# Attention on two images per core: x's splits spread out, a buffer swap, and a new order at the end

### Which function is being tuned?

```python
B, C, H, W = x.shape          # 16, 512, 32, 32
S, d_k = H * W, C // 8        # 1024 tokens, 8 heads of 64
xr = x.reshape(B, C, S).transpose(0, 2, 1)
qkv = (xr @ w_qkv + b_qkv).reshape(B, S, 8, 3 * d_k)
q, k, v = jnp.split(qkv, 3, axis=-1)
attn = jnp.einsum('bihd,bjhd->bijh', q, k) * d_k ** -0.5
attn = jax.nn.softmax(attn, axis=2)
out = jnp.einsum('bijh,bjhd->bihd', attn, v).reshape(B, S, C)
out = (out @ w_proj + b_proj).transpose(0, 2, 1).reshape(B, C, H, W)
return out + x
```

### What was edited?

x's first half of the second image is now split into `os_hl`, and the first image's attention output into the first half of `x_h` and `x_l`. As `os_hl` held the split weights of heads 6 and 7, these are stored and loaded back into `wq_pair`, and heads 0 and 1, which stood there, are stored and loaded back too (`WQ_BACK`). The blocks of x are loaded in units 31 to 47 and split in units 35 to 51. After the bodies VectorE makes the low part of block (0, 3) ahead of the reciprocal, TensorE's order differs, and the last tile is done in two parts of 256 columns, each with its own store.

```diff
-    X_SPLIT = {44 + c: c for c in range(CHUNKS)}
-    X_LOAD = {c + (40 if c < XRING else 42): c for c in range(CHUNKS)}
+    WQ_BACK = {28: (6, 4), 36: (7, 4), 43: (0, 14), 51: (1, 16)}
+    X_SPLIT = {35: 0, 37: 1, 42: 2, 45: 3, 47: 4, 48: 5, 49: 6, 51: 7}
+    X_LOAD = {31: 0, 33: 1, 38: 2, 41: 3, 43: 4, 44: 5, 46: 6, 47: 7}
...
-    W_STORE = {2: 1, 4: 2, 12: 3}
+    W_STORE = {2: 1, 4: 2, 20: 0}
...
-    WP_LOAD = {15: 0, 19: 1, 23: 2, 27: 3}
+    WP_LOAD = {15: 0, 19: 1, 23: 2, 31: 3}
...
-        os_h, os_l = os_hl[:, 0], os_hl[:, 1]
+
+        def x_part(b, j, k, lo, hi):
+
+            return os_hl[:, j, k, lo:hi] if b % 2 and lo < HALF else xs[j][:, k, lo:hi]
...
+        os_h, os_l = (t[:, :, 0:HALF] for t in xs)
...
+        PARTS = [slice(i * HALF // 2, (i + 1) * HALF // 2) for i in range(2)]
+        part_banks = [st[0][:, PARTS[0]], s1[:, PARTS[0]]]
...
-                    if U == 20 and B.first:
+                    if U == 11 and B.first:
                         store_wv()
+                    if U == 27 and B.first:
+                        store_wqk(3)
+                    if U in WQ_BACK and B.first:
+                        head, done = WQ_BACK[U]
+                        sp.wait_ge(wqk_stored[0], 16)
+                        sp.wait_ge(wqk_stored[3], 16)
+                        sp.wait_ge(qk_done, done)
+                        load_wq(head)
...
-            for g in range(8):
+            for g in range(7):
                 sp.wait_ge(out_ready, 8 * (BATCH - 1) + g + 1)
                 sp.dma_start(tile_of(out, BATCH - 1, g), res_last[g]).then_inc(stored[g % 2], 16)
+            for i, part in enumerate(PARTS):
+                sp.wait_ge(out_ready, 8 * BATCH + i)
+                sp.dma_start(tile_of(out, BATCH - 1, 7)[:, part], res_last[7][:, part]).then_inc(stored[1], 16)
...
+            def last_part(i, terms):
+                m = 7 % KT
+                at = slice(HALF + i * HALF // 2, HALF + (i + 1) * HALF // 2)
+                return product(part_banks[i], lambda i, k: wp[i][:, k, m * P:(m + 1) * P],
+                               lambda j, k: xs[j][:, k, at], terms)
...
             for g in range(KT):
                 out_last(g, rest).then_inc(prod_done, 1)
             out_last(6, DONE)
+            pe.wait_ge(recip_done, HALVES * BATCH)
+            last_part(0, DONE)
+            pe.wait_ge(out_ready, 8 * (BATCH - 1) + 1)
+            last_part(1, DONE)
             pe.wait_ge(last_low, 8)
-            out_last(4, rest).then_inc(prod_done, 1)
-            pe.wait_ge(recip_done, HALVES * BATCH)
-            out_last(7, DONE)
-            for g in (5, 6, 7):
+            for g in (4, 5, 6):
                 out_last(g, rest).then_inc(prod_done, 1)
+            for i in range(2):
+                last_part(i, rest).then_inc(prod_done, 1)
...
+            low_last(0, KT - 1, len(OS_LAST) + 1)
             dve.wait_ge(st_done, SLOTS * BATCH + 1)
             nc.vector.reciprocal(rinv[rows, 1, :], st[0][rows, :]).then_inc(recip_done, 1)
-            for n in range(NH):
-                low_last(n, KT - 1, len(OS_LAST) + 1 + n)
-            for g in range(8):
+            for g in range(7):
+                if g == KT - 1:
+                    low_last(1, KT - 1, len(OS_LAST) + 2)
                 dve.wait_ge(prod_done, 8 * (BATCH - 1) + g + 1)
...
+            dve.wait_ge(last_loaded[7], 16)
+            for i, part in enumerate(PARTS):
+                dve.wait_ge(prod_done, 8 * BATCH + i)
+                nc.vector.scalar_tensor_tensor(out=res_last[7][:, part], in0=part_banks[i], scalar=bp[:, KT - 1:KT],
+                                               in1=res_last[7][:, part], op0=ALU.add, op1=ALU.add
+                                               ).then_inc(out_ready, 1)
```

More of the change, by code:

```diff
@@ L162, in attention_kernel, with x_half @@
         os_hl = sb("os_hl", [P, 2, KT, HALF], f32r)
-        os_h, os_l = os_hl[:, 0], os_hl[:, 1]
+        def x_part(b, j, k, lo, hi):
+            return os_hl[:, j, k, lo:hi] if b % 2 and lo < HALF else xs[j][:, k, lo:hi]
+        def x_half(b, j, k, n):
+            return x_part(b, j, k, n * HALF, (n + 1) * HALF)
+        os_h, os_l = (t[:, :, 0:HALF] for t in xs)
         ring_all = sb("ring_all", [P, XRING, HALF])
@@ L352, in store_wqk @@
             def store_wqk(j):
-                sp.wait_ge(wqk_low[j], 2 if j == 3 else 1)
+                sp.wait_ge(wqk_low[j], 2 if j in (0, 3) else 1)
                 sp.dma_start(wq_d[2 * j:2 * j + 2].rearrange("h p s k c -> p h (s k c)"),
@@ L495, in _ @@
                 load_res_last(g)
-            for g in range(8):
+            for g in range(7):
                 sp.wait_ge(out_ready, 8 * (BATCH - 1) + g + 1)
                 sp.dma_start(tile_of(out, BATCH - 1, g), res_last[g]).then_inc(stored[g % 2], 16)
+            for i, part in enumerate(PARTS):
+                sp.wait_ge(out_ready, 8 * BATCH + i)
+                sp.dma_start(tile_of(out, BATCH - 1, 7)[:, part], res_last[7][:, part]).then_inc(stored[1], 16)
             for i in range(2):
-                sp.wait_ge(stored[i], 16 * KT * BATCH + 16)
+                sp.wait_ge(stored[i], 16 * KT * BATCH + 16 + 16 * i)
         @block.tensor
@@ L511, in project_qk @@
             def project_qk(bank, b, head, n, terms):
-                weights = wq[head % 2] if b or head % HEADS < 2 else qk_split[head // 2][:, head % 2]
-                return product(bank[:], lambda i, k: weights[:, i, k, :], lambda j, k: xs[j][:, k, cols(n)], terms)
+                weights = wq[head % 2] if b or head < 2 or head >= 6 else qk_split[head // 2][:, head % 2]
+                return product(bank[:], lambda i, k: weights[:, i, k, :],
+                               lambda j, k: x_half(b + head // HEADS, j, k, n), terms)
             def project_out(bank, g, terms):
@@ L517, in project_out, with project_v @@
                 return product(bank[:], lambda i, k: wp[i][:, k, m * P:(m + 1) * P],
-                               lambda j, k: os_hl[:, j, k, :], terms)
-            def project_v(bank, pair, weights, terms):
+                               lambda j, k: (os_h, os_l)[j][:, k, :], terms)
+            def project_v(bank, b, pair, weights, terms):
                 for tile, e in (divmod(term, NT) for term in terms):
@@ L523, in project_v @@
                     at = (2 * pair + tile) * P
-                    mm = nc.tensor.matmul(bank[:, tile * 4 * D:(tile + 1) * 4 * D], xs[j][:, k, at:at + P],
+                    mm = nc.tensor.matmul(bank[:, tile * 4 * D:(tile + 1) * 4 * D], x_part(b, j, k, at, at + P),
                                           weights[:, i, k, :], start=e == 0, stop=e == NT - 1)
@@ L530, in out_last @@
                 return product(out_banks[g], lambda i, k: wp[i][:, k, m * P:(m + 1) * P],
-                               lambda j, k: xs[j][:, k, cols(n)], terms)
+                               lambda j, k: x_half(BATCH - 1, j, k, n), terms)
+            def last_part(i, terms):
[3 more added lines that the diff above has]
+                               lambda j, k: xs[j][:, k, at], terms)
             def first_scores(head, it, bank):
@@ L561, in first_v @@
             def first_v(pair):
-                project_v(v_banks[pair], pair, wv, range(2 * NT)).then_inc(v_done, 1)
+                project_v(v_banks[pair], 0, pair, wv, range(2 * NT)).then_inc(v_done, 1)
             def early_scores(it):
@@ L667, in body @@
                         if e == 0:
[L668 to L671, removed]
+                            if B.first and head < 6:
+                                pe.wait_ge(wqk_low[head // 2], 1)
+                            elif B.first:
+                                pe.wait_ge(wq_loaded[head % 2], 16 * (head // 2 - 2))
+                            else:
+                                pe.wait_ge(wq_loaded[head % 2], 16 * (head // 2 + 2))
                             if head == HEADS:
@@ L687, in body @@
                                 pe.wait_ge(x_low[j], 2)
-                        mm = project_v(ps_g, i % 4, weights, range(e * 2 * NT // span, (e + 1) * 2 * NT // span))
+                        mm = project_v(ps_g, b + i // 8, i % 4, weights, range(e * 2 * NT // span, (e + 1) * 2 * NT // span))
                         if e == span - 1:
@@ L774, in high_last, with split_x @@
                 act.wait_ge(norm_done, 8 * (BATCH - 1) + 2 * k + n + 1)
-                nc.scalar.activation(xs[0][:, k, cols(n)], o[:, k, cols(n)], ACT.Identity, bias=bv[:, k:k + 1],
+                nc.scalar.activation(x_half(BATCH - 1, 0, k, n), o[:, k, cols(n)], ACT.Identity, bias=bv[:, k:k + 1],
                                      scale=1.0).then_inc(last_high, 1)
-            def split_x(c, src):
-                nc.scalar.activation(xs[0][:, c % KT, cols(c // KT)], src, ACT.Copy).then_inc(x_high, 1)
+            def split_x(b, c, src):
+                nc.scalar.activation(x_half(b, 0, c % KT, c // KT), src, ACT.Copy).then_inc(x_high, 1)
```

(29 more changed lines are left out.)

### What did one profiled run look like?

How to read it: one execution, slowest core, us unless ns; L and a number is a source line. 1 busy time by engine, 2 the same in 40 slices (tenths; PEclk the granted TensorE clock), 3 DMA queues, 4 the chain that set the end, 5 groups by cost and what they waited for, 6 DMA issues and landing times.

```text
span 509.2 us, 7660 instructions; the slowest of 8 cores (507.9 to 509.2 us)
## 1 busy us (share of the span) xinstructions
PE 495.7 (97%) x2322; PEld 402.6 (79%) x2322; DVE 433.6 (85%) x580; ACT 373.5 (73%) x702; POOL 371.3 (73%) x294
## 2 busy tenths in 40 slices
PE   6998999999999999999999999999999999999997
PEld 5796768888888776888888888888888888777775
DVE  2568998989899999999889978889988998999864
ACT  4526977788787889877878667777777878888830
POOL 4437886879767889889677776687766886799850
PEclk9999999999999999999999999999999999999999
DMA  8458453736151383605255461635224262732225
GB/s 217 148 130 182 138 130 94 151 112 146 42 125 21 81 141 97 139 15 117 61 126 134 141 152 43 141 79 125 64 63 110 68 141 40 159 109 64 61 54 166
DMA packets 48567, 55.05 MB, mean 108 GB/s; under 512 B 28911, under 2 KB 30959, under 8 KB 48270
## 3 DMA queue, kind: packets, MB, share of 16 engines
q1 hardware_dynamic: 48526, 54.55, 44.5%
HBM read 20.91 MB, written 8.52 MB: 58 GB/s over the span
## 4 chain that ended last, share of the span: by engine, by line
PE 86%; DVE 6%; issue 3%; DMA 3%; ACT 1%; POOL 0%; SPq 0%; DVEq 0%; ACTq 0%
PE ps_g L508 19%; PE s L535 10%; PE ps_o L555 10%; PE ps_o L557 10%; PE st_all L640 10%; PE st_all L642 10%; PE ps_g L524 7%; DVE acc L926 2%; PE st_all L508 2%; PE st_all L541 1%; DMA s<-sum_d 1%; PE st_all L542 1%; PE ps_o L524 1%; PE acc L524 1%; DMA ring_all<-x_in 1%
## 5 line engine op out<-in xcount | busy, mean ns | idle before, releaser
L1127 POOL TENSOR_TENSOR p_hl<-p,p_hl 128x512 fp32r<-128x512 f32 x256 | 326.7, 1297 | 104.3 <-ACT p_hl L838 104.2
L835 ACT ACTIVATE p<-st_all 128x512 f32<-128x512 f32 x256 | 154.3, 603 | 80.2 <-PE st_all L642 67.2
L929 DVE TENSOR_REDUCE nm<-s 128x1 fp32r<-128x1024 f32 x126 | 153.5, 1218 | 27.1 <-PE s L535 26.8
L926 DVE TENSOR_TENSOR acc<-acc,p 128x512 f32<-128x512 f32 x224 | 155.0, 692 | 8.8 <-ACT p_hl L838 1.9
L838 ACT ACTIVATE p_hl<-st_all 128x512 fp32r<-128x512 f32 x256 | 155.3, 607 | 0.0
L555 PE MATMUL ps_o<-p_hl,v_hl 128*128 128x512 f32 x256 | 100.6, 393 | 0.6 <-POOL p_hl L1127 0.5
L640 PE MATMUL st_all<-q,k 128*128 128x512 f32 x256 | 99.9, 390 | 0.6 <-issue 0.6
L557 PE MATMUL ps_o<-p_hl,v_hl 128*128 128x512 f32 x256 | 100.1, 391 | 0.0
L642 PE MATMUL st_all<-q,k 128*128 128x512 f32 x256 | 99.9, 390 | 0.0
L535 PE MATMUL s<-k,q 128*128 128x512 f32 x248 | 77.7, 395 | 2.3 <-DVE nm L929 2.0
L555 PEld LDWEIGHTS ps_o<-p_hl,v_hl 128*128 128x128 f32 x256 | 48.1, 188 | 16.1 <-issue 3.6
(11 more groups left out here) (154 smaller groups left out, 653.1 us busy)
## 6 DMA issues: line engine op xcount, KB each, us to landing
k<-qk_h SPq DMA_DIRECT2D x32, 256.0 KB, 4.1
ring_all<-x_in SPq DMA_DIRECT2D x16, 256.0 KB, 4.9
q<-qk_h SPq DMA_DIRECT2D x16, 256.0 KB, 3.8
q<-qk_l SPq DMA_DIRECT2D x16, 256.0 KB, 4.8
k<-qk_l SPq DMA_DIRECT2D x16, 256.0 KB, 5.1
q<-q SPq DMA_DIRECT2D x31, 128.0 KB, 5.1
rinv<-rinv_d SPq DMA_DIRECT2D x31, 128.0 KB, 3.0
wq_pair<-wq_d SPq DMA_DIRECT2D x6, 512.0 KB, 5.4
```

The lines of the kernel that those rows point to most:

```text
L835: nc.scalar.activation(p[:, to, :], st[slot % RING][:], ACT.Exp, scale=SCALE)
L926: nc.vector.tensor_tensor(acc[:], acc[:], probs, ALU.add).then_inc(acc_done, 1)
L929: nc.vector.tensor_reduce(nm[:, it:it + 1], bank, AXX, ALU.max, negate=True).then_inc(max_done, 1)
L1127: nc.gpsimd.tensor_tensor(p_l[:, to, :], p[:, to, :], p_h[:, to, :].bitcast(f32), ALU.subtract).then_inc(pl_done, 1)
```

### How fast was the old version?

| | |
|---|---|
| time, median of 3 runs | 511.77 us |
| time of the profiled execution | 511.18 us |
| its span, slowest core | 509.2 us (507.9 to 509.2) |
| TensorE (PE) busy | 495.7 us, 97% |
| VectorE (DVE) busy | 433.6 us, 85% |
| ScalarE (ACT) busy | 373.5 us, 73% |
| GpSimd (POOL) busy | 371.3 us, 73% |
| chain that ended last | PE 86%, DVE 6%, issue 3%, DMA 3%, ACT 1% |
| DMA | 55.05 MB, mean 108 GB/s |
| stores of weights, 1024 KB each | 4.2 to 6.1 us to landing |
| last two tiles' stores, 256 KB each | 2.5 us to landing |
| granted TensorE clock | 0.999 to 1.000 on all cores |

### What did the forecast say?

The prediction took TensorE, busy 97% of the span, to bound the kernel. The middle's 1.1 us and the end's 1.7 us sum to 2.8 us, from 511.8 to 509.0 us, range 507.4 to 511.0.

### Did it help?

The kernel now needs 0.51% less time.

The changed kernel takes 509.02 us (median of 6 runs, lowest 508.57) against 512.1 us for the kernel before in the same runs. The ratio is 0.9949, 95% interval 0.9934 to 0.9964, so 2.6 us are gone (0.0051 x 512; by the interval 1.8 to 3.4 us). One execution in six of either kernel here was disturbed and took 574 us; the ratios leave such executions out, and without them the medians are 508.89 and 511.77 us, 2.9 us apart and inside that interval.

The account below looks back on a forecast made before the run.

Parts of the forecast that it names:

- What bounds the kernel: Whole kernel: TensorE, busy 97% of the span, bounds it; the change can only bring back what TensorE idles.
- The middle: Units 35 to 51: spreading the splits removes the 0.4 us wait and part of the 1.2 us wait, 1.1 us together.
- the price of the two waits: Around units 46 to 48: TensorE waits 1.2 us for a maximum and 0.4 us for the low part of x.
- Whose crowd it was: Units 46 to 48: two splits of x crowd VectorE beside the maxima and sums, so TensorE waits.
- The end: After the bodies: the new order and the last tile in two parts together give 1.7 us.
- The term for TensorE's idle time: At the long reciprocal: block (0, 3) comes first, so TensorE's 0.92 us idle, about 1.1 us against its pace, goes.
- The order of the events: At the end: reciprocal ends 1.2 us later, about 496.1; its second consumer is met at about 499.4, before 501.5.
- The half tiles: Last tile: 24 half-width matmuls cost nothing; last VectorE operation from 0.75 to about 0.4 us, last store some 0.3 us less.
- The way to no gain: Units 35 to 45: newly loaded GpSimd and VectorE run late and cost 2 to 3 us, which gives 511.5 us.

### Why was the prediction right, and where its terms were off?

The forecast was 509.0 us, 2.8 us less than before; measured were 509.02 us and 2.6 us. That they agree so closely is luck: two terms missed in opposite directions.

The main cause of the gain is that TensorE, which bounds the kernel, no longer waits at three known places: 1.55 us come from spreading the splits of x over units 35 to 51, and 0.95 us from the end, where a new order gives 1.20 us and the split last tile takes 0.25 us back. The stretches below are medians over the eight cores of one profiled execution of each kernel; the end is the stretch from the start of the last maximum to the end of VectorE's last operation.

**What bounds the kernel.** The prediction said that TensorE bounds it and that the change can only bring back idle time. TensorE was busy for 495.7 us before and after, and its waits of 1.2 us for a maximum, 0.4 us for x's low part and 0.9 us at the end are gone. This held.

**The middle, forecast 1.1 us, measured 1.55 us.** In the kernel before, VectorE subtracts two low parts of x in units 46 and 47 beside the maxima and sums, falls behind, and TensorE waits for it. With the buffers swapped but the splits put back in the old units, the 16 units around them took 56.22 us, as before, and with the new units 54.67 us. So the spacing of the splits is the cause; the swap and the 3 MB of stores and reloads have no part of their own in the median over the cores. On four of 48 cores the same stretch was 0.1 to 1 us longer with them, three times with TensorE waiting for a load, so a price on single cores is not excluded.

The term that was mis-sized is the price of the two waits. The prediction took their idle time, 1.2 + 0.4 = 1.6 us, though at the end of the kernel it counted a wait against TensorE's pace. TensorE's rows at the two waits, before:

```profile
200.75 0.39 PE L642 MATMUL st_all<-q,k 128*128 128x512 f32 x1
202.33 0.73 PE L535 MATMUL s<-k,q 128*128 128x512 f32 x2 [1.20 <-DVE nm L929]
...
203.60 0.40 PE L557 MATMUL ps_o<-p_hl,v_hl 128*128 128x512 f32 x1
204.38 0.35 PE L524 MATMUL ps_g<-wv,x_h 128*128 128x256 f32 x1 [0.39 <-DVE x_l L1028]
```

Matmuls of 512 columns start 0.227 us apart here, so the two waits cost (1.58 - 0.23) + (0.78 - 0.23) = 1.9 us on this core, the slowest, and 2.0 us on the others. The prediction then took off 0.5 us because units 45 and 49 now hold a split beside the close of a half, and GpSimd one beside a normalisation in unit 35. The waits list is empty from 150 to 230 us after the change, but the list leaves out idle time under 0.15 us, and TensorE's rows show two new hold-ups, 0.22 us in front of plain scores and 0.19 us in front of a projection:

```profile
200.08 0.39 PE L671 MATMUL st_all<-q,k 128*128 128x512 f32 x1
200.53 0.73 PE L564 MATMUL s<-k,q 128*128 128x512 f32 x2
...
209.79 0.39 PE L586 MATMUL ps_o<-p_hl,v_hl 128*128 128x512 f32 x1
210.21 0.98 PE L530 MATMUL ps_g<-os_hl,wq_pair 128*128 128x512 f32 x3
```

So there was something to take off, about 0.4 us, and 1.9 - 0.4 = 1.5 us is near the 1.55 us that the stretch shows. That these hold-ups come from the units that the prediction named is not shown. Added up over these 16 units, what TensorE's matmuls lost against their pace fell from 2.9 us (2.92 to 2.94 on the cores) to 1.4 us (1.33 to 1.41).

**Whose crowd it was.** The prediction named VectorE. With blocks 0 and 1 alone moved early the stretch took 55.72 us: 0.50 us of the gain comes with the two blocks whose low parts are GpSimd's, 1.05 us with the other six. Part of what VectorE spent there was waiting for GpSimd. VectorE's and GpSimd's timelines of the kernel before:

```profile
198.39 1.50 DVE L1028 TENSOR_TENSOR x_l<-ring_all,x_h 128x512 fp32r<-128x512 f32 x1
202.80 1.44 DVE L1028 TENSOR_TENSOR x_l<-ring_all,x_h 128x512 fp32r<-128x512 f32 x1
```

```profile
196.79 2.54 POOL L1127 TENSOR_TENSOR p_hl<-p,p_hl 128x512 fp32r<-128x512 f32 x2
199.61 4.08 POOL L1127 TENSOR_TENSOR p_hl<-p,p_hl 128x512 fp32r<-128x512 f32 x3 [0.27 <-ACT p_hl L838]
```

The subtraction takes 0.69 us where it doesn't meet GpSimd, but 1.50 and 1.44 us here, and each ends 0.55 us after a GpSimd instruction does (196.79 + 2.54 = 199.33 and 199.89; 199.61 + 4.08 = 203.69 and 204.24). The other seven cores show the same 0.55 us. The two subtractions cost VectorE 2.9 us, not 2 x 0.69 = 1.4 us. The Trainium skill, "SBUF — State Buffer", section "SBUF: two separate sides", states that a VectorE instruction with two inputs in SBUF and a GpSimd instruction that reads SBUF take turns: the one that starts first keeps the shared port for its whole instruction, and the other is blocked. The trace agrees, 1.50 us against 0.69 us. How much of the 1.55 us hangs on it was not tried; it is not all, as in the changed kernel the subtraction for block 2 still takes 1.54 us and TensorE doesn't wait for it.

**The end, forecast 1.7 us, measured 0.95 us.** The term for TensorE's idle time was right: 1.1 us forecast, and 1.20 us measured with the new order and the last tile whole (37.67 against 36.47 us from the last maximum to VectorE's last operation). Putting the one low-part instruction back behind the reciprocal lost 1.2 us (37.92 against 36.72 us), so that instruction is the cause; whether it would be enough with TensorE's old order was not tried. The order of the events was also as forecast: the reciprocal ends 1.0 to 1.7 us later against the last maximum, TensorE never waits for it, and the low part that hangs on it is done 2.3 us before TensorE needs it (497.40 against 499.71 us; the forecast had 499.4 against 501.5 us).

**The half tiles, forecast a gain of 0.65 us, measured a loss of 0.25 us.** This step failed, in three terms.

- The matmuls of half width were called no cost. They take 24 x 0.12 = 2.88 us against 12 x 0.227 = 2.72 us, and TensorE's last matmul starts 0.28 us later than with the whole tile (9.57 against 9.29 us, counted from the first matmul that comes behind the wait of before).
- VectorE's last operation was to take 0.4 us instead of 0.75 us. It takes 0.48 us, and it doesn't start when its matmuls are done: TensorE delivers the two halves 0.36 us apart, while VectorE is still busy with tile 6 and then needs 0.39 us for a half. From the start of TensorE's last matmul to the end of VectorE's last operation it is 1.14 us with half tiles and 1.18 us with a whole one, 0.04 us gained and not 0.35 us.
- The last store was to land 0.3 us sooner, a figure for which the prediction had no row. From VectorE's last operation to the end of the span it is 3.1 us before, with the half tiles and with the whole tile.

**The way to no gain** that the prediction feared was late low parts of the probabilities or late maxima in units 35 to 45, at 2 to 3 us. In the changed kernel no matmul in these units starts more than 0.25 us behind its pace.

### What carries over to other kernels?

Helper work that crowds one engine for two or three units can cost the bounding engine although the average shows room (VectorE is busy 85%); move it to units with slack, and free the buffer for that if transfers have room, which was worth 1.55 us here. Price a wait by the distance of the matmuls' starts and not by the idle time: 1.9 us against 1.6 us here. In a tail, look for a short instruction queued behind a long one that it doesn't need: it was one line for 1.2 us. Splitting the last tile pays only if the engine behind keeps up and the store gets shorter; here neither was so, and it cost 0.25 us.

### What did the hardware show that was not expected?

- The same subtraction of 128 x 512 elements took 0.68 to 1.69 us on VectorE, depending on whether a GpSimd instruction was under way. A profile shows this as a longer instruction, with no idle time and nobody waited for. What is held are instructions with both inputs in SBUF. In the kernel before, over all cores, the subtraction from x's ring took 1.09 to 1.69 us when it started with more than 0.4 us of a GpSimd instruction still ahead (26 times) and 0.68 to 0.79 us otherwise (38 times). The sums `acc<-acc,p`, whose one input lies in PSUM, took 0.68 to 0.70 us in either case (797 and 995 times).
- It goes the other way too. GpSimd's last normalisation took 1.76 us on all cores before, started 0.14 us into VectorE's low part `x_l<-o,bv,x_h` with two inputs in SBUF, and 1.76 us again with that order restored. In the changed kernel it took 1.30 us, started 0.14 us into a VectorE instruction of the same kind and length whose first input lies in PSUM (`ring_all<-s,bp,ring_all`).
- A last store of 128 KB was not seen to land faster than one of 256 KB. Over the eight cores the last store took 2.34 to 3.23 us to landing with 256 KB (before) and 2.15 to 3.24 us with 128 KB (changed), where two of them follow closely on one of 256 KB. Over the cores of all runs the time from VectorE's last operation to the end ranges from 2.6 to 4.2 us, with no order by size.
